# A cross-attention and routed-FFN layer: query weights loaded first, the first batch's preparation in smaller parts, the second batch's preparation later

## The chip, the cores and the metric

One core of a Trainium2 chip runs the whole program in one launch. The metric is device time in microseconds (us) of that core; the median over three runs is compared.

## The reference

The input x has 4 batches of 256 tokens with 128 features, and a context of the same shape. The layer is

```
x   = x + attention(layernorm(x), ctx, ctx)       # 16 heads of 8 features, causal,
                                                  # scores (q.k + relative) / sqrt(8)
x   = x + ffn(layernorm(x))                       # 8 experts 128 -> 256 -> 128, relu,
                                                  # softmax gate, the best 2 of 8, renormalised
```

The relative term of a score is the product of the query with a row of the table Er (256 x 8) that depends on query minus key; the kernel's host part lays this table out as shifted "windows", so that one matmul of contraction 128 adds the key product and the relative product. Everything is float32.

## The kernel before

The attention is cut into 32 **blocks** of 32 queries, eight to each batch; block n of a batch (k = n mod 8) sees 32(k+1) keys. The eight blocks of a batch use two halves of its queries: s = 0 for k = 0 to 3, s = 1 for k = 4 to 7. For each block, TensorE computes the scores (`scores`, L855 the products, L864 the causal mask), VectorE takes the maxima (`maxima`, L1325 and L1329), ScalarE the exponentials (`exponents`, L1166), TensorE turns them (`turn`, L885), VectorE and ScalarE copy the turned block out (`turned_out` L1343, `act_out` L1148), and once a half is complete, TensorE multiplies with the values (`values`, L905).

The moving operand of the scores is `windows`: half of its rows hold table chunks (loads from `in_er`, L584 and L585), the other half the keys kT of the batch, spread by transfers inside the chip (`spread_keys`, L589). Both are issued from SP's queue, the first batch's in this order: three table chunks, the rest of x, spread 1 and 2, table chunk 3-4, spread 3 and 4, table chunk 5-7 in one piece (672 KB each half), spread 5, 6 and 7. The chunk and the spread of k must have landed before block k of batch 0.

The stationary operand is `q_mix`: each query expanded so that one matmul serves eight heads. It is made of two parts. The "rows" part: the queries q_sb are multiplied with a row mask into `q_expand` (`expand`, L677 on POOL; `expand0`, L1304 on VectorE for the first half of batch 0), turned by TensorE (steps ROWS_0 to ROWS_3, L817) and copied out (ScalarE L1131 and L1134; for batch 0 partly VectorE, `second_half_rows`, L1310). The "heads" part: the turned queries qT are multiplied with a head mask into q_mix (`heads`, L685 on POOL, 1024 columns a call; `heads0`, L1316 on VectorE for the first half of batch 0). From batch 2 on, the heads part is a set of small transfers.

The preparation of a batch is a list of steps. For batch 0: LN_T (turn x, L775), Q (queries, L781), Q_T (turn them, L800), KV (values, L769), ROWS_0 to ROWS_3. For b > 0: K_LN_T (keys, and turned x, L786 and L788), V_Q (values and queries, L792 and L795), Q_T, ROWS_0 to ROWS_3. The table `PREP_AT` says after which block each step of a batch is done; each engine's program walks the 32 blocks in order, and takes its share of the steps at that block, so the order on every engine is fixed when the kernel is written. In the kernel before, the steps of batch 1 lie at blocks 0 to 6, one each. `keep_clock` puts dummy matmuls (L1048) on TensorE between the first steps.

POOL's program is a fixed list too: memsets, the power of 2 numbers for the first rows (L667), expand(1), heads(0, 1), a power (L707), expand(2), heads(1, 0), expand(3), heads(1, 1), another power, and so on; expand(2) and expand(3) are the two halves of batch 1.

Block 4 is the first that reads the second half of batch 0's queries, block 8 the first of batch 1. After the attention come the routed feed-forward of batches 0 and 1 (rows are scattered to slots and 15 slot tiles computed) and the dense one of batches 2 and 3.

## Time and profile before

| what | value |
|---|---|
| median of 3 runs | 173.14 us (172.59, 173.14, 174.33) |
| the profiled execution's own time | 173.77 us |
| its span in the trace | 171.6 us |
| TensorE (PE) busy | 154.7 us, 90% |
| VectorE (DVE) busy | 118.1 us, 69% |
| ScalarE (ACT) busy | 97.6 us, 57% |
| GpSimd (POOL) busy | 74.9 us, 44% |
| granted TensorE clock | 0.999 over the span |

The busy times overlap; only the chain of waits, read for the stretch in question, tells what a microsecond there is worth. A row of the timeline gives start, duration, engine, line, operation and, in brackets, how long the engine sat idle before it and what released it. Matmul ends are modelled, so that the start of the next instruction is the better measure of how long a group of matmuls holds TensorE.

### The profile page before, as it was taken

How to read it: one execution, taken by the hardware profiler on the slowest of the kernel's cores; microseconds unless marked ns; L12 is line 12 of the kernel's file. 1: busy time of each engine (PE TensorE's matmuls, PEld its weight loads, DVE VectorE, ACT ScalarE, POOL GpSimd, SP SyncE). 2: the span in 40 equal slices, each digit the busy share in tenths (PEclk: the TensorE clock that was granted, in tenths of full speed). 3: DMA queues.
4: the chain of work that ended last, by engine and by line, in shares of the span. 5: the costliest groups of instructions: out<-in, count | busy, mean ns of one | idle time of the engine just before them, and what ended most of it. 6: DMA issues, size and time to landing. Idle time of an engine off the chain costs nothing.

```text
span 171.6 us, 4790 instructions
## 1 busy us (share of the span) xinstructions
PE 154.7 (90%) x1754; PEld 129.0 (75%) x1755; DVE 118.1 (69%) x392; ACT 97.6 (57%) x266; POOL 74.9 (44%) x80
## 2 busy tenths in 40 slices
PE   6887797999999999998988797888899999999993
PEld 3456576778887788886877685577799999889992
DVE  2398974486978597977699888947289436635722
ACT  2384686894596793596783645474435435335350
POOL 8139599820355500547844406777510007720000
PEclk9999999999999999999999999999999999999999
DMA  5869999998893699412896158899932211211101
GB/s 147 251 149 245 219 191 225 190 237 186 256 306 34 50 240 201 89 12 17 145 246 164 46 141 240 276 303 277 373 104 61 61 52 31 61 31 34 51 12 31
DMA packets 34887, 25.68 MB, mean 150 GB/s; under 512 B 13648, under 2 KB 31040, under 8 KB 34736
## 3 DMA queue, kind: packets, MB, share of 16 engines
q1 hardware_dynamic: 32896, 22.49, 53.3%
q0 software_dynamic: 1376, 2.14, 6.1%
q10 hardware_dynamic: 592, 0.74, 1.3%
q8 instruction: 14, 0.23, 0.6%
q14 instruction: 9, 0.07, 0.1%
HBM read 11.59 MB, written 4.13 MB: 92 GB/s over the span
## 4 chain that ended last, share of the span: by engine, by line
PE 54%; DVE 21%; DMA 7%; POOL 7%; issue 6%; ACT 2%; SPq 0%; DVEq 0%; POOLq 0%
PE sc L855 11%; PE sc L1040 8%; PE sc L1025 8%; PE pt L885 7%; DVE probsT L1343 5%; POOL ctxT L726 4%; DMA kT<-slot_in,row_at 4%; PE pt L985 3%; PE prep_ps L817 3%; DMA wqkv<-in_wqkv 2%; PE sc L971 2%; DVE neg_max L1329 2%; PE tile_ps L905 2%; ACT probs L1166 1%; DVE q_sb L1295 1%
## 5 line engine op out<-in xcount | busy, mean ns | idle before, releaser
L1166 ACT ACTIVATE probs<-sc,neg_max 128x32 f32<-128x32 f32 (+7 forms) x128 | 39.4, 378 | 29.5 <-DVE neg_max L1329 15.9
L855 PE MATMUL sc<-windows,q_mix 128*64 128x128 f32 (+7 forms) x512 | 41.1, 299 | 1.9 <-issue 1.2
L855 PEld LDWEIGHTS sc<-windows,q_mix 128*64 128x64 f32 x512 | 26.6, 137 | 9.9 <-issue 5.2
L1343 DVE COPY probsT<-pt 128x512 f32<-128x512 f32 (+3 forms) x48 | 24.4, 508 | 8.0 <-PE pt L885 7.3
L885 PE MATMUL pt<-wide,probs 128*128 128x128 f32 (+3 forms) x172 | 25.7, 282 | 3.6 <-ACT probs L1166 3.6
L677 POOL TENSOR_TENSOR q_expand<-q_sb,wide 128x512 f32<-128x512 f32 x14 | 15.4, 1120 | 27.9 <-DVE v_one L1288 22.2
L885 PEld LDWEIGHTS pt<-wide,probs 128*128 128x128 f32 (+3 forms) x172 | 17.8, 131 | 9.2 <-ACT probs L1166 5.3
L1203 ACT ACTIVATE hT<-sc,packed 128x256 f32<-128x256 f32 x32 | 13.4, 470 | 16.8 <-PE sc L1025 16.8
L1542 DVE SCALAR_TENSOR_TENSOR x<-sc,gates,x 128x128 f32<-128x128 f32 x32 | 9.7, 346 | 14.1 <-PE sc L1040 14.1
L1040 PEld LDWEIGHTS sc<-packed,hT 128*128 128x128 f32 x128 | 16.7, 191 | 1.0 <-ACT hT L1203 0.2
L1329 DVE TENSOR_REDUCE neg_max<-sc 128x4 f32<-128x128 f32 (+7 forms) x32 | 16.1, 502 | 1.7 <-PE sc L864 1.3
L1040 PE MATMUL sc<-packed,hT 128*128 128x128 f32 x128 | 17.0, 275 | 0.0
L1025 PE MATMUL sc<-xn2T,packed 128*128 128x256 f32 x64 | 16.7, 384 | 0.0
L1325 DVE TENSOR_REDUCE neg_max<-sc 128x2 f32<-128x256 f32 (+4 forms) x20 | 11.1, 553 | 5.8 <-PE sc L864 5.7
L757 POOL DMA_INDIRECT ctxT<-slot_out,result_at x8 | 7.7, 963 | 15.4 <-DMA slot_out<-xT 13.2
L864 PE MATMUL sc<-mask_bf 128*64 128x64 bf16 x128 | 12.8, 193 | 0.0
L905 PE MATMUL tile_ps<-probsT,v_one 128*32 128x128 f32 x384 | 12.1, 275 | 0.4 <-DVE attn L1351 0.4
L685 POOL TENSOR_TENSOR q_mix<-qT,wide 64x1024 f32<-64x1024 f32 x6 | 12.3, 2047 | 0.5
L1025 PEld LDWEIGHTS sc<-xn2T,packed 128*128 128x128 f32 x64 | 10.9, 191 | 1.1
L1148 ACT ACTIVATE probsT<-pt 32x512 f32<-32x512 f32 (+3 forms) x16 | 9.5, 592 | 3.9 <-PE pt L885 3.7
L905 PEld LDWEIGHTS tile_ps<-probsT,v_one 128*32 128x32 f32 x384 | 10.0, 110 | 1.6 <-issue 1.3
L697 POOL TENSOR_TENSOR rstd<-var_eps,minus_half 128x2 f32<-128x2 f32 x4 | 2.8, 711 | 18.4 <-DVE var_eps L1359 13.8
(187 smaller groups left out, 262.1 us busy)
## 6 DMA issues: line engine op xcount, KB each, us to landing
packed<-in_packed SPq DMA_DIRECT2D x4, 514.0 KB
windows<-kT SPq DMA_DIRECT2D x8, 256.0 KB
slot_in<-zeros SPq DMA_DIRECT2D x1, 2048.0 KB, 9.5
q_mix<-in_packed SPq DMA_DIRECT2D x7, 257.0 KB, 3.3
windows<-kT SPq DMA_DIRECT2D x8, 224.0 KB, 4.6
windows<-kT SPq DMA_DIRECT2D x8, 192.0 KB
windows<-in_er SPq DMA_DIRECT2D x2, 672.0 KB, 9.4
windows<-in_packed SPq DMA_DIRECT2D x5, 257.0 KB, 3.3
```

Source lines behind the costliest of these rows:

```text
L677: last = pool.tensor_tensor(*expand_operands(s, half), ALU.mult)
L685: pool.tensor_tensor(*heads_operands(b, s, half, 0, P // ROWS), ALU.mult).then_inc(heads_ready, 1)
L855: pe.matmul(sc[n % 2][HP * half:HP * (half + 1), g, 0:keys], q_mix[:, b % 2, half, s, group, :, :].rearrange("p h r -> p (h r)"), windows[ ...
L864: mm = pe.matmul(sc[n % 2][HP * half:HP * (half + 1), g - 1:g + 1, keys - BLOCK:keys], mask_bf[:, 0:HP], masks.rearrange("p (g c) -> p g c ...
L885: mm = pe.transpose(pt[unit % 2][0:m * keys, i * P:(i + 1) * P], probs[:, n % 3, m * i * pitch(n) + key0:m * i * pitch(n) + key0 + m * key ...
L905: mm = pe.matmul(tile_ps[VW * q:VW * (q + 1), P * m:P * (m + 1)], v_one[:, 2 * b + c, 4 * m + q, :], probsT[:, s + c, 4 * m + q, :], start ...
L1025: mm = pe.matmul(h_ps[i % 2][:, c, :], packed[:, e, P * c:P * (c + 1)], tok, start=True, stop=True)
L1040: mm = pe.matmul(o_ps[i % 2][:, s, :], hT[:, (i + PAIRS) % HT_BUFS, c, s * P:(s + 1) * P], packed[:, e, HID + D * c:HID + D * (c + 1)], st ...
L1166: last = act.activation(probs[:, n % 3, g * pitch(n):g * pitch(n) + keys], sc[n % 2][:, g, 0:keys], ACT.Exp, bias=neg_max[:, n % 4, g:g + 1])
L1203: last = act.activation(hT[:, (i + PAIRS) % HT_BUFS, c, :], h_ps[i % 2][:, c, :], ACT.Relu, bias=packed[:, e, 2 * HID + c:2 * HID + c + 1])
L1329: dve.tensor_reduce(neg_max[:, n % 4, g0:], sc[n % 2][:, g0:, 0:keys], AX.X, ALU.max, negate=True).then_inc(max_ready, 1)
L1343: last = dve.tensor_copy(out, src)
```

## The change

Nothing is computed differently; the order of the first 40 us is.

- SP loads the query weights as a transfer of their own, ahead of the key and value weights; TensorE centres them and computes Q before the keys of batch 0.
- Table chunks 3 to 7 are loaded one by one, each just ahead of the spread of its k. Of x and the context only the rows of batch 1 are loaded at the start; those of batches 2 and 3 are issued from SP's queue at n == 2 of its loop.
- On VectorE, `expand0` is four instructions of 256 columns for two of 512, with a semaphore after each two; `heads0` is done in three pieces (groups 0-3, 4-7, 8-15) in place of two (0-3, 4-15), the last one after the maxima of block 0, as is the copy of the values (KV).
- On POOL, heads(0, 1) is split: groups 0-3 (`first_heads`) after expand(1), the rest (768 columns a call) after expand(2). heads(1, 0) moves behind expand(3). Block 4 waits for the first part, block 5 for the rest.
- The steps of batch 1 move from blocks 0 to 6 to blocks 2, 2, 3, 4, 5, 6, 7. ROWS_2 and ROWS_3 of batch 0 move from after block 0 to after block 1. qT is double.
- The zeros of `probsT` (2 x 2048 columns) are written by VectorE at its very start instead of by ScalarE; those of `v_one` (2944 columns on POOL before) half by ScalarE, half by POOL later in four pieces. Four dummy matmuls after block 0 are dropped.

```diff
-WARM = (6, 2, 0, 2, 2, 0, 4, 4)
-ER_CHUNKS = ((0, 1), (1, 2), (2, 3), (3, 5), (5, PER_BATCH))
+WARM = (6, 2, 0, 2, 2, 0, 4)
+ER_FIRST = 3
 PREP_AT = [[] for n in range(BLOCKS)]
+FIRST_PREP = (2, 2, 3, 4, 5, 6, 7)
 for _b in range(1, B):
     for _i, _step in enumerate(STEPS):
-        PREP_AT[PER_BATCH * (_b - 1) + _i].append((_b, _step))
+        PREP_AT[FIRST_PREP[_i] if _b == 1 else PER_BATCH * (_b - 1) + _i].append((_b, _step))
...
-            sp.dma_start(wqkv[:, :], t["wqkv"]).then_inc(wqkv_loaded, 16)
+            sp.dma_start(wqkv[:, 0:D], t["wqkv"][:, 0:D]).then_inc(wq_loaded, 16)
+            sp.dma_start(wqkv[:, D:], t["wqkv"][:, D:]).then_inc(wqkv_loaded, 16)
...
-            for k0, k1 in ER_CHUNKS[:3]:
-                er_load(k0, k1)
-            sp.dma_start(x_sb[:, 2:TILES, :], x_in[:, 2:TILES, :]).then_inc(rest_loaded, 16)
+            for k in range(ER_FIRST):
+                er_load(k)
+            sp.dma_start(x_sb[:, 2:4, :], x_in[:, 2:4, :]).then_inc(rest_loaded, 16)
             sp.wait_ge(k0_copied, 1)
             spread_keys(0, 1)
             spread_keys(0, 2)
-            er_load(*ER_CHUNKS[3])
-            spread_keys(0, 3)
-            spread_keys(0, 4)
-            er_load(*ER_CHUNKS[4])
-            for k in range(5, PER_BATCH):
+            for k in range(ER_FIRST, PER_BATCH):
+                er_load(k)
                 spread_keys(0, k)
...
+                if n == 2:
+                    sp.dma_start(x_sb[:, 4:TILES, :], x_in[:, 4:TILES, :]).then_inc(late_loaded, 16)
+                    sp.dma_start(ctxT[:, 2 * S:B * S], t["ctxT"][:, 2 * S:B * S]).then_inc(late_loaded, 16)
...
-            pool.memset(v_one[:, :, :, DH + 1:VW], 0.0).then_inc(filled, 1)
...
+            def first_heads():
+
+                for half in range(2):
+                    pool.tensor_tensor(*heads_operands(0, 1, half, 0, GROUPS), ALU.mult).then_inc(heads_first, 1)
+                    pool.wait_ge(heads_first, half + 1)
...
-            pool.wait_ge(heads0_ready, 1)
+            pool.wait_ge(heads0_ready, 2)
             expand(1)
-            heads(0, 1)
...
             first_power(1, 2, 4)
+            first_heads()
...
                 expand(2 * b)
                 if b == 1:
-                    heads(1, 0)
+                    heads(0, 1, GROUPS)
                 expand(2 * b + 1)
                 if b == 1:
+                    heads(1, 0)
                     heads(1, 1)
                     first_power(2, 4, TILES)
+                    for u in range(TILES // 2, TILES):
+                        pool.memset(v_one[:, u, :, DH + 1:VW], 0.0).then_inc(v_zeroed, 1)
...
+                    else:
+                        pe.wait_ge(rest_loaded, 32)
+                        pe.wait_ge(rows_copied, 3)
+                        pe.wait_ge(half2_copied, 2)
...
+                    elif n == FIRST_BLOCK[1]:
+                        pe.wait_ge(heads_first, 2)
...
+                elif n == FIRST_BLOCK[1] + 1:
+                    pe.wait_ge(heads_ready, 2)
...
-            pe.wait_ge(wqkv_loaded, 16)
+            pe.wait_ge(wq_loaded, 16)
             pe.wait_ge(centre_ready, 1)
             pe.matmul(sc[0][:, 2, 0:D], centre[:, :], wqT[:, :], start=True, stop=True).then_inc(wq_done, 1)
+            prep(0, Q)
+            pe.wait_ge(wqkv_loaded, 16)
             pe.wait_ge(ctx_loaded, 16)
             pe.matmul(k0_ps, wkT[:, :], ctxT[:, 0:S], start=True, stop=True).then_inc(k0_done, 1)
...
+            act.activation(v_one[:, 0:TILES // 2, :, DH + 1:VW], zeros[:, 0:1].unsqueeze(2).unsqueeze(3).to_broadcast(
+                [P, TILES // 2, H, VW - DH - 1]), ACT.Copy).then_inc(v_zeroed, 1)
...
+            for c in (0, 2):
+                dve.memset(probsT[:, c, :, :], 0.0).then_inc(probs_zeroed, 1)
...
             second_half_rows(1)
-            dve.wait_ge(k0_copied, 1)
-            prep_out(0, KV)
-            heads0(GROUPS, P // ROWS)
+            heads0(GROUPS, 2 * GROUPS)
             for n in range(BLOCKS):
                 maxima(n)
                 if n == 0:
-                    second_half_rows(2)
-                    second_half_rows(3)
+                    prep_out(0, KV)
+                    heads0(2 * GROUPS, P // ROWS)
+                    dve.wait_ge(rest_loaded, 32)
+                    variances(2, 4)
...
+                if n == 1:
+                    second_half_rows(2)
+                    second_half_rows(3)
                 if n == LATE_VARIANCES:
+                    dve.wait_ge(late_loaded, 32)
                     variances(4, TILES)
```

TensorE, from the preparation of batch 1 to block 2 (scores of block 1 are 64 columns wide, of block 2 96), the kernel before:

```order
L786 MATMUL prep_ps<-ctxT,wqkv 128x256 [waits rest_loaded]
L788 MATMUL prep_ps<-wide,x_sb 128x128 x2
L855 MATMUL sc<-windows,q_mix 64x64 [waits spread_1,er_loaded_1,heads0_ready]
L855 MATMUL sc<-windows,q_mix 64x64 x3
L864 MATMUL sc<-mask_bf 64x2x32 x2
L855 MATMUL sc<-windows,q_mix 64x64 x4
L864 MATMUL sc<-mask_bf 64x2x32 x2
L885 MATMUL pt<-wide,probs 128x128 [waits exp_done]
L792 MATMUL prep_ps<-wqkv,ctxT 128x128 [waits prep_copied]
L792 MATMUL prep_ps<-wqkv,ctxT 128x128
L795 MATMUL prep_ps<-wqc,xT 128x128 x2
L855 MATMUL sc<-windows,q_mix 64x96 [waits exp_done,spread_2,er_loaded_2]
```

The same steps in the changed kernel, where they follow the scores of block 2 and the turning of block 1 (L906) and stand ahead of block 3 (128 columns; L804, L806, L810, L813 and L879 are what L786, L788, L792, L795 and L855 were):

```order
L906 MATMUL pt<-wide,probs 128x128 [waits exp_done]
L906 MATMUL pt<-wide,probs 128x128
L804 MATMUL prep_ps<-ctxT,wqkv 128x256 [waits half2_copied,rows_copied,rest_loaded]
L806 MATMUL prep_ps<-wide,x_sb 128x128 x2
L810 MATMUL prep_ps<-wqkv,ctxT 128x128 [waits prep_copied]
L810 MATMUL prep_ps<-wqkv,ctxT 128x128
L813 MATMUL prep_ps<-wqc,xT 128x128 x2
L879 MATMUL sc<-windows,q_mix 64x128 [waits exp_done,spread_3,er_loaded_3]
```

The two steps moved two blocks back, and now stand directly behind one another, with no block's scores between them.

POOL, from expand(1) on, the kernel before (q_expand is `expand`, q_mix is `heads`, rstd is a power):

```order
L677 TENSOR_TENSOR q_expand<-q_sb,wide 128x8x64 [waits prep_copied,heads0_ready,const_loaded]
L677 TENSOR_TENSOR q_expand<-q_sb,wide 128x8x64
L685 TENSOR_TENSOR q_mix<-qT,wide 64x1024 [waits prep_copied,expanded]
L685 TENSOR_TENSOR q_mix<-qT,wide 64x1024 [waits heads_ready]
L707 TENSOR_TENSOR rstd<-var_eps,minus_half 128x2 [waits var_ready,heads_ready]
L677 TENSOR_TENSOR q_expand<-q_sb,wide 128x8x64 [waits prep_done,prep_copied]
L677 TENSOR_TENSOR q_expand<-q_sb,wide 128x8x64
L685 TENSOR_TENSOR q_mix<-qT,wide 64x1024 [waits prep_copied,expanded]
L685 TENSOR_TENSOR q_mix<-qT,wide 64x1024 [waits heads_ready]
```

And in the changed kernel (L682 is `expand`, L696 `first_heads`, L690 `heads`, L717 the power):

```order
L682 TENSOR_TENSOR q_expand<-q_sb,wide 128x8x64 [waits prep_copied,heads0_ready,const_loaded]
L682 TENSOR_TENSOR q_expand<-q_sb,wide 128x8x64
L717 TENSOR_TENSOR rstd<-var_eps,minus_half 128x2 [waits var_ready,expanded]
L696 TENSOR_TENSOR q_mix<-qT,wide 64x256
L696 TENSOR_TENSOR q_mix<-qT,wide 64x256 [waits heads_first]
L682 TENSOR_TENSOR q_expand<-q_sb,wide 128x8x64 [waits prep_done,prep_copied,heads_first]
L682 TENSOR_TENSOR q_expand<-q_sb,wide 128x8x64
L690 TENSOR_TENSOR q_mix<-qT,wide 64x768 [waits prep_copied,expanded]
L690 TENSOR_TENSOR q_mix<-qT,wide 64x768 [waits heads_ready]
```

Three quarters of heads(0, 1) went from behind expand(1) to behind expand(2), which waits for the queries of batch 1.

## Rows read from the trace of the kernel before

**Rows 1.** The page, the chain that ended last, by engine.
```profile
PE 54%; DVE 21%; DMA 7%; POOL 7%; issue 6%; ACT 2%; SPq 0%; DVEq 0%; POOLq 0%
```

**Rows 2.** Timeline of PE: start us, us, what; block 5's first scores.
```profile
27.78 0.87 PE L855 MATMUL sc<-windows,q_mix 128*64 128x192 f32 x8 [1.25 <-issue]
```

**Rows 3.** Timeline of SP's queue: the spreads of k = 5 and later.
```profile
16.03 10.87 SPq L589 DMA_DIRECT2D windows<-kT  x10
```

**Rows 4.** The spreads of the first 45 us by their line.
```profile
DMA to landing us min/median/max: 2.1/5.1/11.7
```

**Rows 5.** The chain of waits in order of time, blocks 5 to 8.
```profile
31.42 0.44 PE prep_ps L817 x4
...
38.05 0.35 PE sc L855 x8
```

**Rows 6.** Timeline of POOL: the start, expand(1), expand(2) and heads(1, 0).
```profile
0.74 0.63 POOL L659 MEMSET zeros<- 128x640 bf16 x1 [0.29 <-POOLq L1666]
...
1.74 2.61 POOL L664 MEMSET v_one<- 128x2944 f32 x1
...
11.30 2.86 POOL L677 TENSOR_TENSOR q_expand<-q_sb,wide 128x512 f32<-128x512 f32 x2 [5.48 <-DVE q_mix L1316]
...
21.31 2.09 POOL L677 TENSOR_TENSOR q_expand<-q_sb,wide 128x512 f32<-128x512 f32 x2 [1.63 <-DVE v_one L1288]
23.48 3.97 POOL L685 TENSOR_TENSOR q_mix<-qT,wide 64x1024 f32<-64x1024 f32 x2
```

**Rows 7.** Timeline of VectorE, 8 to 22.4 us.
```profile
8.01 0.61 DVE L1295 SCALAR_TENSOR_TENSOR q_sb<-pt,rstd,bq_scaled 128x128 f32<-128x128 f32 x2 [1.93 <-PE pt L781]
8.65 1.29 DVE L1304 TENSOR_TENSOR q_expand<-q_sb,wide 128x512 f32<-128x512 f32 x2
...
10.31 0.85 DVE L1316 TENSOR_TENSOR q_mix<-qT,wide 64x256 f32<-64x256 f32 x2
...
12.30 2.68 DVE L1316 TENSOR_TENSOR q_mix<-qT,wide 64x768 f32<-64x768 f32 x2
15.01 0.29 DVE L1329 TENSOR_REDUCE neg_max<-sc 128x4 f32<-128x128 f32 x1
15.22 0.67 DVE L1310 COPY q_mix<-tile_ps 64x512 f32<-64x512 f32 x1
...
16.93 0.48 DVE L1271 TENSOR_SCALAR kT<-prep_ps,wqkv 128x256 f32<-128x256 f32 x1 [0.44 <-PE prep_ps L788]
...
17.66 0.47 DVE L1550 BATCH_NORM_STATS2 stats<-x_sb 128x6 f32<-128x128 f32 x2
...
18.76 0.41 DVE L1329 TENSOR_REDUCE neg_max<-sc 128x4 f32<-128x256 f32 x1
19.09 1.17 DVE L1343 COPY probsT<-pt 32x128 f32<-32x128 f32 x4
20.29 0.61 DVE L1295 SCALAR_TENSOR_TENSOR q_sb<-prep_ps,rstd,bq_scaled 128x128 f32<-128x128 f32 x2
...
21.15 0.55 DVE L1329 TENSOR_REDUCE neg_max<-sc 128x4 f32<-128x384 f32 x1
21.61 0.84 DVE L1343 COPY probsT<-pt 64x256 f32<-64x256 f32 x2
```

**Rows 8.** Timeline of PE, 6 to 18.4 us.
```profile
6.27 1.20 PE L1059 MATMUL sc<-ctxT,wqkv 128*128 128x256 f32 x2
7.28 0.62 PE L781 MATMUL pt<-wqc,xT 128*128 128x128 f32 x4
...
12.76 0.42 PE L855 MATMUL sc<-windows,q_mix 128*64 128x32 f32 x8 [0.60 <-ACT q_mix L1131]
...
13.28 0.20 PE L864 MATMUL sc<-mask_bf 128*64 128x64 bf16 x2
...
16.07 0.59 PE L786 MATMUL prep_ps<-ctxT,wqkv 128*128 128x256 f32 x2
...
17.80 0.71 PE L792 MATMUL prep_ps<-wqkv,ctxT 128*128 128x128 f32 x4
```

More of the change, by code:

```diff
@@ L427, in prep_bank @@
                     ROWS_1: sc[1][:, 2:4, :].rearrange("p g n -> p (g n)"),
-                    ROWS_2: tile_ps, ROWS_3: pt[1]}[step]
+                    ROWS_2: prep_ps, ROWS_3: tile_ps}[step]
         def turned_operands(n, c):
@@ L452, in heads_operands @@
             shape = [HP, g1 - g0, HALF, ROWS]
-            q = qT[rows, s, ROWS * g0:ROWS * g1].rearrange("p (g r) -> p g r", r=ROWS)
+            q = qT[rows, b % 2, s, ROWS * g0:ROWS * g1].rearrange("p (g r) -> p g r", r=ROWS)
             mask = head_mask[rows, HALF * half:HALF * (half + 1)]
@@ L461, in head_operands @@
             return (q_mix[rows, b % 2, h // HALF, :, :, h % HALF, :].rearrange("p s g r -> p (s g) r"),
-                    qT[rows, :, :].rearrange("p s (g r) -> p (s g) r", r=ROWS))
+                    qT[rows, b % 2, :, :].rearrange("p s (g r) -> p (s g) r", r=ROWS))
         def rows_operands(b, i, half):
@@ L481, in build @@
         const_loaded = sem("const_loaded")
-        er_loaded = {k0: sem(f"er_loaded_{k0}") for k0, _ in ER_CHUNKS}
+        er_loaded = [sem(f"er_loaded_{k}") for k in range(PER_BATCH)]
         mask_loaded = sem("mask_loaded")
         wqkv_loaded = sem("wqkv_loaded")
+        heads_first = sem("heads_first")
+        v_zeroed = sem("v_zeroed")
+        late_loaded = sem("late_loaded")
+        wq_loaded = sem("wq_loaded")
         ctx_loaded = sem("ctx_loaded")
@@ L1054, in _ @@
             keep_clock(WARM[1])
-            pe.wait_ge(wqkv_loaded, 16)
+            pe.wait_ge(wq_loaded, 16)
             pe.wait_ge(centre_ready, 1)
             pe.matmul(sc[0][:, 2, 0:D], centre[:, :], wqT[:, :], start=True, stop=True).then_inc(wq_done, 1)
+            prep(0, Q)
+            pe.wait_ge(wqkv_loaded, 16)
             pe.wait_ge(ctx_loaded, 16)
             pe.matmul(k0_ps, wkT[:, :], ctxT[:, 0:S], start=True, stop=True).then_inc(k0_done, 1)
-            for i, step in enumerate((Q, Q_T, KV, ROWS_0, ROWS_1)):
+            keep_clock(WARM[2])
+            for i, step in enumerate((Q_T, KV, ROWS_0, ROWS_1)):
                 prep(0, step)
-                keep_clock(WARM[2 + i])
+                keep_clock(WARM[3 + i])
             for n in range(BLOCKS):
                 scores(n)
-                if n == 0:
-                    prep(0, ROWS_2)
-                    prep(0, ROWS_3)
                 if n in VALUES_AT:
                     values(VALUES_AT[n])
-                if n == 0:
-                    keep_clock(WARM[-1], sc[1])
                 if n in PREP_FIRST:
@@ L1076, in _ @@
                     turn(m)
+                if n == 1:
+                    prep(0, ROWS_2)
+                    prep(0, ROWS_3)
                 if n not in PREP_FIRST:
@@ L1223, in _ @@
                 exponents(n)
-                if n == 0:
+                if n == 1:
                     rows_out(0, 2)
                     rows_out(0, 3)
-                    act.activation(probsT[:, 2, :, :].rearrange("p h q -> p (h q)"), nothing, ACT.Copy
-                                   ).then_inc(probs_zeroed, 1)
                 for b, step in PREP_AT[n]:
@@ L1302, in expand0 @@
                 dve.wait_ge(prep_copied, copied_count(0, Q))
-                for half in range(2):
-                    last = dve.tensor_tensor(*expand_operands(0, half), ALU.mult)
-                last.then_inc(expanded0, 1)
+                for h0 in (0, 4):
+                    for half in range(2):
+                        last = dve.tensor_tensor(*[v[:, h0:h0 + 4] for v in expand_operands(0, half)], ALU.mult)
+                    last.then_inc(expanded0, 1)
             def second_half_rows(i):
```

52 lines of the change are left out of this document (23 added, 29 removed).

## The prediction

> **What bounds the kernel now.** I read the page's chain first: more than half of it is TensorE [rows 1]. But the change touches only the first 40 us, so I went on to the timeline there. Two facts decide. First, TensorE idles 1.25 us before block 5, at 27.78 us, and no engine released it [rows 2]: its exponentials were long done, and what remains of its waits is a transfer. The spreads of k = 5 to 7 were issued from 16.03 us on, behind 1.3 MB of table [rows 3], and the slowest spread of this stretch took 11.7 us to land [rows 4]: 16.03 + 11.7 = 27.7 us. **Block 5 waits for DMA.** Second, from there to block 8 at 38 us the chain is TensorE without a gap [rows 5]. So whatever moves block 5 moves the end by as much, and what happens in blocks 0 to 4 counts only as far as it reaches block 5. The change takes the DMA wait away: the table now comes in pieces of 192 KB and less a half, and 512 KB of x and context come later. Ahead of spread 5 there are 1.4 MB fewer of 5.1 MB; at the same pace (5.1 MB in 27.7 us, 0.18 a us) it lands some 7 us earlier. I ask what is late next.
>
> **The start.** Before, Q (L781) stood behind the key matmul (L1059) and started at 7.28 us [rows 8]. Now it is held by VectorE, whose queue opens with two memsets of 2048 columns. No row shows a memset of VectorE. From its reductions of 128 and 384 columns, 0.29 and 0.55 us [rows 7], a column costs 1.0 ns, so 2.2 us each; POOL's memset of 2944 columns gives 0.89 ns, 1.8 us each [rows 6]; at half a column's time they would be 1.1 us. I take 2.2 twice: from 0.7 us (POOL's first memset is at 0.74 [rows 6]) to 5.1 us. Then the centring constant 0.2, the variances 1.1 (17.66 to 18.76 [rows 7]) and the copy of turned x 0.4: Q at about 6.8 us, 0.5 us earlier than before, perhaps 0.3 after the slow clock of this stretch (L1059 took 1.20 us for what L786 did in 0.59 [rows 8]). The Trainium skill, in "VectorE: DVE Perf Modes", section "Zero memsets can be issued as uint32 (trn2)", says that a memset takes a cycle an element whatever the type, which would be an estimate of 2.13 us each: a reason against putting them in front of this chain, and near my value. With the lower bound Q would be held by the weights' centring instead, and start at most 0.4 us sooner. `expand0` in four instructions costs four times 0.43 (0.85 for two of 256 columns) for 1.29 before, 0.4 more [rows 7], but its first half is out sooner. Block 0 started at 12.76 us, released by ScalarE's third rows copy [rows 8]; that chain moves by 0.3 to 0.4 us. **Block 0: 12.4 us.** ScalarE loses two 2048-column copies and gains one of 1472; all lie in its waits, at nothing.
>
> **VectorE's queue to the queries of batch 1.** From here VectorE has no gap, so I add it up. Block 0's scores end 0.7 us after their start (12.76 to 13.48 [rows 8]): 13.1. Maxima 0.3; values of batch 0, a read of 256 columns, 0.4; `heads0` of 512 columns twice: 1.3 if alone (as L1304), 1.8 beside POOL's expand(1), by 2.68 us for 768 columns in that company, while POOL's own pair took 2.86 there and 2.09 alone [rows 6, 7]. POOL's expand(1) now starts at 12.9 us, so 1.8. Variances 1.1, maxima of block 1 0.35, the four turned copies 1.2, two rows copies at 0.65, maxima of block 2 0.45, turned copies 0.85, keys and turned x until TensorE has V_Q 0.85 (16.93 to 17.80 [rows 7, 8]). Sum 8.6: **V_Q starts at 21.7 us**, against 17.80. TensorE's K_LN_T needs the rows copies only and was done by 19.5; TensorE then stands two us, with block 3 queued behind V_Q. V_Q to VectorE 1.2 us (0.73 for four passes, 7.28 to 8.01 [rows 7, 8], and 0.45 for four more), then 1.0 until POOL takes it up (20.29 to 21.31 [rows 6, 7]): **POOL's expand(2) starts at 23.9 us**, against 21.31.
>
> **What is late next.** On POOL expand(2) takes 2.1 us, and now three quarters of heads(0, 1) are queued behind it: 768 of 1024 columns of 3.97 us, 3.0 us [rows 6]. Block 5 waits for these: 23.9 + 2.1 + 3.0 + 0.1 = **29.1 us, 1.3 us later** than 27.78. Blocks 3 (22.8) and 4 (24.7) are a little late as well but hide under this. POOL itself idled before 23.9 with the inputs of that heads work ready since 10 us.
>
> **After block 5.** The steps of batch 1 lie one block further back from here: TensorE has ROWS_1, ROWS_2 and ROWS_3 between block 5 and block 8 where it had two of them: 0.44 us more on the chain [rows 5]. Each of these has its cover: expand(3) ends near 35.2 us for ROWS_2 near 35.7; heads(1, 0), 4 us, ends at 39.2, and block 8 comes at 27.78 + 10.2 + 1.75 = 39.7 us. If POOL were 0.5 us slower it would be the bound. The late loads land near 33 us by their bytes, the variances of batches 2 and 3 ask at 36. POOL's memsets of v_one fall at 44 us, where POOL idled before; nothing.
>
> **Sum:** +1.3 and +0.45, **+1.75 us**. The profiled execution took 173.77 us, so 175.5 beside it; the median of the three runs is 173.14, 0.6 lower, and I give **174.9 us**. Ends of the unknown terms: `heads0` alone instead of in company -0.5, faster memsets and start -0.4, small sums rounded up -0.4: +0.5. The other way contention in other places and POOL as the bound of block 8: +3.
>
> **Rivals.**
> 1. *VectorE's stretch is shorter and the removed DMA wait pays (faster).* Place: V_Q's queries of batch 1. From expand(2) starting before 22.1 us on (1.75 us sooner than I have it) the kernel gains, and a microsecond for each further one, until blocks 3 and 4 have no gap. If it starts at 20.3: 1.8 us gained, 171.3. For it: the old wait was real and block 1's maxima do come 2 us earlier than 18.76. Against: 8.6 us of row durations on one engine and 5.1 on POOL are hard to shrink. 0.14.
> 2. *The delays cancel (no change).* The POOL chain ends within half a microsecond of 27.78, or the extra ROWS step falls into idle time: 173.1 to 173.9. For it: each of my terms is rounded up a little. 0.20.
> 3. *TensorE's clock falls.* The granted clock reads 1.00 throughout, but the level of 1.2 GHz shows in L1059 beside L786 [rows 8]. Four dummy matmuls go, and there are now gaps of two us at 19.5 and at 27 us; before the longest between blocks was 1.25. If it falls in one, the matmuls of the next stretch take twice as long, some 1.5 us for each time: 177 to 178. The Trainium skill, "TensorE: Matmul & The Clock Gate", section "What's actually happening", says that the clock goes to half after an idle stretch; by that rule this change loses more than I sum. Against it the clock stayed up after the 1.25 us. 0.12.
> 4. *My forecast*, +0.5 to +3: 0.54.
>
> **How the numbers follow.** About 1% (1.7 us) is what a measurement here tells from no change. My forecast lies on that line: half of its 0.54 and rival 3 and a little of the forecast's upper part give slower 0.44; the other part and rival 2 give same 0.42; faster 0.14. Range: the bounds +0.5 and +3 leave 0.46 out; extended through rival 2 down to 172.6 and through most of rival 3 up to 177.4 it leaves out 0.2.
>
> **What would show it.** In the changed trace: V_Q (L810) at 21 to 22.5 us; expand(2) (L682, second pair) released by the values' copy near 23.9; block 5 (L879, 192 columns) released by POOL's q_mix (L690), not by a transfer; block 8 near 39.7. If block 5 starts before 27.3 us, or is again released by nothing that an engine did, the forecast fails at that step. If matmuls of 256 columns take 0.6 us each after 20 us, rival 3 holds.

## The result: 179.4 us, 3.8% slower

The changed kernel took 179.39 us (median of 4, 178.98 to 181.09), the kernel before, timed beside it, 172.87 us: a ratio of 1.038 with a 95% interval of 1.030 to 1.046. I had forecast 174.9 us and at most 177.4. It is slower, as the likelier part of the forecast said, but by 6.5 us where I had summed 1.75, and the time lies outside the range. Here and below a median is over all executions of a kernel, while a ratio leaves out executions that lie over 1.5% above the fastest of their kernel.

The profiled execution took 181.09 us, the slowest of the four, and 1.7 above their median. Its page, in 40 slices of 4.5 us:

```profile
span 179.3 us, 4805 instructions
...
PEclk9999659998589999999999999999999999999999
...
PE 53%; DVE 24%; DMA 6%; issue 4%; ACT 4%; POOL 4%; SPq 3%; DVEq 0%; POOLq 0%
```

Two things are to be read here. DMA keeps its part of the chain (6% against 7% in [rows 1]). And the granted clock, full everywhere before, has two dips, at 18 to 27 us and at 40 to 49 us. I then read off when each block's first scores start on TensorE, before and after: block 0 12.76 and 12.09, block 3 21.66 and 23.63, block 5 27.78 and 30.12, block 8 37.98 and 40.76, **block 9 40.92 and 48.51**, block 16 63.14 and 71.34, block 31 108.95 and 117.27. So the loss is +2.3 at block 5, +2.8 at block 8, +7.6 at block 9 and +8.2 from block 16 on. It is made in two places, and the larger is between blocks 8 and 9. The rows of blocks 8 and 9 in the kernel before, and of block 8 in the changed one (its block 9 is shown below):

```profile
37.98 0.42 PE L855 MATMUL sc<-windows,q_mix 128*64 128x32 f32 x8
...
40.92 0.45 PE L855 MATMUL sc<-windows,q_mix 128*64 128x64 f32 x8
```

```profile
40.76 0.42 PE L879 MATMUL sc<-windows,q_mix 128*64 128x32 f32 x8
```

A caution on the first number: four traces of kernels whose start is that of the kernel before have block 0 at 11.81 (`a2_dma_var_late`), 12.03 (`b_rows3_late`), 12.24 (`a_dma_only`) and 12.76 us (before). So a difference of 0.7 us at block 0 shows nothing, and counted from each kernel's own block 0 the loss at block 5 is 3.0 us and not 2.3.

**First place, up to block 5.** The timelines of TensorE, VectorE and POOL (start us, us long, what; in brackets the idle time before it and what ended it):

```profile
1.24 1.76 DVE L1579 MEMSET probsT<- 128x2048 f32 x1 [1.24 <-PEq L1689]
3.38 1.76 DVE L1579 MEMSET probsT<- 128x2048 f32 x1 [0.38 <-issue]
5.06 0.16 DVE L1581 TENSOR_SCALAR centre<-wide 128x128 f32<-128x128 f32 x1
...
6.56 0.68 PE L795 MATMUL pt<-wqc,xT 128*128 128x128 f32 x4 [0.46 <-DVE xT L1286]
...
12.09 0.42 PE L879 MATMUL sc<-windows,q_mix 128*64 128x32 f32 x8 [0.60 <-ACT q_mix L1156]
...
21.62 1.22 PE L810 MATMUL prep_ps<-wqkv,ctxT 128*128 128x128 f32 x4 [1.50 <-DVE xT L1294]
22.64 1.06 PE L813 MATMUL prep_ps<-wqc,xT 128*128 128x128 f32 x4
...
24.81 2.09 POOL L682 TENSOR_TENSOR q_expand<-q_sb,wide 128x512 f32<-128x512 f32 x2 [5.92 <-issue]
26.98 3.09 POOL L690 TENSOR_TENSOR q_mix<-qT,wide 64x768 f32<-64x768 f32 x2
...
30.12 0.87 PE L879 MATMUL sc<-windows,q_mix 128*64 128x192 f32 x8 [0.88 <-POOL q_mix L690]
```

VectorE's queue hands the turned x of batch 1 over at 21.6 us and V_Q follows (I had 21.7). Block 5, released by nothing an engine did in [rows 2], is now released by POOL's `q_mix`, the rest of heads(0, 1) behind expand(2). But V_Q's two groups take 1.22 and 1.06 us where L792 took 0.71 in [rows 8]: the matmuls run at 1.2 GHz (granted clock 0.50 from 20 to 24 us, below).

**Second place, block 8 to block 9.** The late context is asked for at 31.72 (row of SP's queue) and lands at 37.45:

```profile
31.72 0.53 SPq L627 DMA_DIRECT2D ctxT<-in_ctxT  x1
...
37.45 0.87 DVE L1570 BATCH_NORM_STATS2 stats<-x_sb 128x6 f32<-128x128 f32 x4 [0.19 <-DMA ctxT<-in_ctxT]
...
38.77 1.59 DVE L1575 TENSOR_SCALAR var_eps<-mean_var 128x4 f32<-128x4 f32 x1
...
40.28 0.68 DVE L1345 TENSOR_REDUCE neg_max<-sc 128x2 f32<-128x512 f32 x1
...
40.99 0.84 ACT L1191 ACTIVATE probs<-sc,neg_max 128x256 f32<-128x256 f32 x2 [1.51 <-DVE neg_max L1345]
...
43.66 0.59 ACT L1159 ACTIVATE q_mix<-prep_ps 64x512 f32<-64x512 f32 x1
...
44.40 1.19 PE L804 MATMUL prep_ps<-ctxT,wqkv 128*128 128x256 f32 x2 [2.91 <-ACT q_mix L1159]
45.81 1.91 PE L906 MATMUL pt<-wide,probs 128*128 128x128 f32 x8
...
48.51 0.70 PE L879 MATMUL sc<-windows,q_mix 128*64 128x64 f32 x8
```

Read it as a chain. VectorE does the variances of batches 2 and 3 ahead of block 7's maxima, so these come at 40.28. ScalarE has waited 1.51 us for them; its exponentials, a turned copy and then the copies of ROWS_3 follow, the last at 43.66. K_LN_T of batch 2, which shares a bank with ROWS_3 and stands at the head of block 8's steps, waits 2.91 us for that copy. And when TensorE goes on, everything takes twice as long: the turning 1.91 us, for 1.09 at full clock. The clock by stretch (the fourth column from the right is POOL's, then the clock, the DMA share, GB/s):

```profile
20.00:24.00 4.00, 2.50 (x13) 2.15 (x14) 1.79 (x5) 1.02 (x4) 0.00 (x0) 0.50 1.05 225
24.00:28.00 4.00, 4.00 (x44) 3.52 (x42) 2.82 (x8) 1.25 (x4) 3.11 (x3) 0.70 1.10 219
...
40.00:44.00 4.00, 1.48 (x28) 1.20 (x26) 2.35 (x5) 2.97 (x7) 2.73 (x6) 0.94 1.06 228
44.00:48.00 4.00, 3.60 (x15) 3.35 (x16) 1.09 (x3) 0.84 (x4) 0.00 (x0) 0.50 0.12 26
```

So three suspects stand for the second place: the late inputs and the variances, the extra step (ROWS_3 now at block 7), and the clock.

### The profile page after: what moved, and what is told of

It reads as the page before. It is cut to its first block, busy times and chain, and to the rows that moved or that the text cites. A ratio compares the mean times of both kernels' runs of the same rounds, so it can differ in the third digit from the quotient of the medians.

```text
span 179.3 us, 4805 instructions
## 1 busy us (share of the span) xinstructions
PE 158.2 (88%) x1751; PEld 132.1 (74%) x1751; DVE 122.9 (69%) x398; ACT 95.7 (53%) x265; POOL 72.8 (41%) x85
## 3 DMA queue, kind: packets, MB, share of 16 engines
q0 software_dynamic: 1376, 2.14, 6.1%
## 4 chain that ended last, share of the span: by engine, by line
PE 53%; DVE 24%; DMA 6%; issue 4%; ACT 4%; POOL 4%; SPq 3%; DVEq 0%; POOLq 0%
PE sc L879 9%; PE sc L1064 8%; PE sc L1049 8%; PE pt L906 6%; DVE probsT L1363 5%; PE pt L1009 4%; POOL ctxT L737 4%; PE tile_ps L929 3%; DMA ctxT<-in_ctxT 3%; PE sc L995 3%; DMA ctxT<-slot_in,row_at 3%; DVE neg_max L1349 2%; SPq L595 2%; DVE probsT L1579 2%; ACT probs L1191 2%
## 5 line engine op out<-in xcount | busy, mean ns | idle before, releaser
L879 PE MATMUL sc<-windows,q_mix 128*64 128x128 f32 (+7 forms) x512 | 42.3, 307 | 1.6 <-POOL q_mix L690 0.9
L879 PEld LDWEIGHTS sc<-windows,q_mix 128*64 128x64 f32 x512 | 27.5, 142 | 9.9 <-issue 3.8
L906 PE MATMUL pt<-wide,probs 128*128 128x128 f32 (+3 forms) x172 | 27.0, 292 | 5.2 <-ACT probs L1191 5.2
L682 POOL TENSOR_TENSOR q_expand<-q_sb,wide 128x512 f32<-128x512 f32 x14 | 14.6, 1065 | 33.9 <-DVE v_one L1307 22.3
L906 PEld LDWEIGHTS pt<-wide,probs 128*128 128x128 f32 (+3 forms) x172 | 19.0, 137 | 10.7 <-ACT probs L1191 6.7
L690 POOL TENSOR_TENSOR q_mix<-qT,wide 64x1024 f32<-64x1024 f32 (+1 forms) x6 | 10.8, 1800 | 0.5
```

The source lines that it names most:

```text
L682: last = pool.tensor_tensor(*expand_operands(s, half), ALU.mult)
L879: pe.matmul(sc[n % 2][HP * half:HP * (half + 1), g, 0:keys], q_mix[:, b % 2, half, s, group, :, :].rearrange("p h r -> p (h r)"), windows[ ...
L906: mm = pe.transpose(pt[unit % 2][0:m * keys, i * P:(i + 1) * P], probs[:, n % 3, m * i * pitch(n) + key0:m * i * pitch(n) + key0 + m * key ...
```

## Experiments

Each ratio is to the kernel before on the same chip, with its 95% interval.

### The transfers alone, and ROWS_3 alone, on the kernel before

`a_dma_only`: table chunk by chunk, inputs of batches 2 and 3 late, nothing else.

```diff
-ER_CHUNKS = ((0, 1), (1, 2), (2, 3), (3, 5), (5, PER_BATCH))
+ER_CHUNKS = tuple((k, k + 1) for k in range(PER_BATCH))
...
+                if n == 2:
+                    sp.dma_start(x_sb[:, 4:TILES, :], x_in[:, 4:TILES, :]).then_inc(late_loaded, 16)
+                    sp.dma_start(ctxT[:, 2 * S:B * S], t["ctxT"][:, 2 * S:B * S]).then_inc(late_loaded, 16)
...
                 if n == LATE_VARIANCES:
+                    dve.wait_ge(late_loaded, 32)
```

> The kernel before with only the transfers of the change: table chunks one by one, x and context of batches 2 and 3 loaded later from SP's queue. Theory (the loss of the change comes from waits in the order of POOL, TensorE and ScalarE, not from transfers): block 5 no longer waits for a transfer and starts near 26.6 us instead of 27.78, so about 1.2 us faster than before, 171.7. Rival (the late loads or the finer chunks cost something themselves, since the changed kernel's variances waited for the late context): no gain or slower, above 173.

Measured: 176.05 us, ratio 1.013 (1.004 to 1.022): slower, as the rival had it. Block 5 at 25.94, 1.8 us earlier than before, block 8 at 36.15, and then 7.73 us to block 9.

```profile
36.93 0.87 DVE L1552 BATCH_NORM_STATS2 stats<-x_sb 128x6 f32<-128x128 f32 x4 [3.84 <-DMA ctxT<-in_ctxT]
...
41.13 1.97 PE L887 MATMUL pt<-wide,probs 128*128 128x128 f32 x8 [3.25 <-ACT probs L1168]
```

The removed DMA wait was real. Of the 1.84 us at block 5, 0.52 stood there at block 0 already (12.24 for 12.76, with an unchanged start), so the wait was worth 1.3 us, the idle time of [rows 2]. But here VectorE waits 3.84 us for the late context, TensorE then 3.25 us, and it comes back at half clock (0.50 from 40 to 44 us). The executions tell the wait from the clock: the one whose mean granted clock was 1.00 took 173.77 us, two at 0.98 and 0.99 took 175.87 and 176.24. So in that one execution the waits without a fall cost 1.0 us net against the kernel before, and the fall cost the others 2.1 to 2.5 more.

`b_rows3_late`: the kernel before with the one step moved.

```diff
-        PREP_AT[PER_BATCH * (_b - 1) + _i].append((_b, _step))
+        PREP_AT[PER_BATCH * (_b - 1) + _i + (_b == 1 and _step == ROWS_3)].append((_b, _step))
```

> The kernel before with one step moved: ROWS_3 of batch 1 after block 7 instead of block 6, as in the change. Theory (K_LN_T of batch 2 at block 8 waits until ScalarE has copied ROWS_3, which now stands behind the exponentials of block 7): TensorE idles about 2 us ahead of L786 at 38.6 us, and the kernel is 1.5 to 2.5 us slower, more if the clock falls in the gap. Rival (the step's place is harmless, the wait in the changed kernel only came from VectorE's late maxima): within 0.5 us of before.

Measured: 175.12 us, ratio 1.012 (1.008 to 1.016): one step one block later costs 2 us, in a kernel whose inputs were all there. Block 8 stands at 37.37, block 9 at 43.52, 6.15 us for 2.94.

```profile
38.99 0.59 ACT L1134 ACTIVATE q_mix<-prep_ps 64x512 f32<-64x512 f32 x1
...
39.72 0.92 PE L786 MATMUL prep_ps<-ctxT,wqkv 128*128 128x256 f32 x2 [1.64 <-ACT q_mix L1134]
...
40.86 1.91 PE L885 MATMUL pt<-wide,probs 128*128 128x128 f32 x8
```

The same wait for ScalarE's copy, 1.64 us, and the same slow turning behind it. Of the ten executions the four whose mean clock rounds to 1.00 took 173.76, 173.80, 174.24 and 175.40 us, five others at 0.99 took 174.53 to 175.42. By their medians (174.02 and 175.15) the wait without a fall costs 1.2 us, and the fall 1.1 on top. Both suspects cost something alone.

### Taking the causes out of the changed kernel, one at a time

`c_var_late`: the variances of batches 2 and 3 one block later.

```diff
-LATE_VARIANCES = 6
+LATE_VARIANCES = 7
```

> The changed kernel with the variances of batches 2 and 3 after block 7's maxima instead of ahead of them. They held VectorE from 37.45 to 40.36 us, 1.59 us of it in one tiny instruction beside POOL's heads. Theory: the exponentials of block 7 and the copy of ROWS_3 come about 1.4 us sooner, TensorE's wait of 2.9 us ahead of K_LN_T shrinks to about 1.5, and if the clock then holds the kernel gains 1.4 to 4 us over the changed one: 175.5 to 178. Rival (the wait comes from ROWS_3's place alone): 0 to 0.5 us gained.

Measured: 177.26 us, ratio 1.026 (1.019 to 1.033), 2.1 us less than the changed kernel. The two intervals overlap a little, but the slowest of its four executions (178.47) is faster than the fastest of the changed kernel (178.98). Block 8 to block 9 takes 4.48 us for 7.75.

```profile
42.96 0.67 PE L804 MATMUL prep_ps<-ctxT,wqkv 128*128 128x256 f32 x2 [1.63 <-ACT q_mix L1159]
...
43.68 1.04 PE L906 MATMUL pt<-wide,probs 128*128 128x128 f32 x8
```

1.63 us of the wait is left, as long as in `b_rows3_late`, and the clock did not fall behind it this time.

`d_dummies8`: 12 matmuls that nobody reads ahead of K_LN_T of batch 2.

```diff
+                if n == PER_BATCH:
+                    pe.wait_ge(pv_copied, 1)
+                    keep_tile(12)
                 if n in PREP_FIRST:
```

> The changed kernel with 12 dummy matmuls of 512 columns (about 2.6 us at the fast clock) put into TensorE's wait ahead of K_LN_T of batch 2 at block 8. The wait itself stays. Theory: the clock stays at its upper level through 42 to 50 us and the kernel gains what the slow stretch costs, about 2 us over the changed one: 177.4. Rival (the clock's fall lies in other waits and costs nothing): within 0.5 us of the changed kernel, 179.4.

Measured: 179.17 us, ratio 1.036 (1.030 to 1.043).

```profile
44.49 0.67 PE L804 MATMUL prep_ps<-ctxT,wqkv 128*128 128x256 f32 x2 [0.22 <-ACT q_mix L1167]
...
45.22 1.04 PE L906 MATMUL pt<-wide,probs 128*128 128x128 f32 x8
```

In the stretch it did what the clock theory says: K_LN_T starts as late as before (44.49 for 44.40), but at full speed, and block 9 comes 5.77 us after block 8 instead of 7.75. That puts a price of 2.0 us on the slow clock in this pair of profiled executions, and at block 31 the one with the dummies is 2.7 us ahead (114.58 for 117.27). In the medians it is hardly to be seen (0.2 us, inside the interval). The mean clocks suggest why: the profiled execution of the changed kernel had 0.962, its others 0.970 to 0.977, all four of this kernel 0.979 to 0.981. The profiled one was the hardest hit, and so it probably overstates what a fall cost in the usual one. For the median this run decides nothing.

`e_heads_early`: the rest of heads(0, 1) goes ahead of expand(2) on POOL, into the time in which POOL idled.

```diff
             first_heads()
+            heads(0, 1, GROUPS)
...
-                if b == 1:
-                    heads(0, 1, GROUPS)
                 expand(2 * b + 1)
```

> The changed kernel with the rest of heads(0, 1) on POOL directly behind its first part, ahead of expand(2) and so not behind the queries of batch 1. Theory: block 5 no longer waits for POOL and starts about 1 us earlier, near 29.1, released by TensorE's own work on block 4; but block 7's maxima stay behind the late context (landed at 37.4), so that little of it reaches the end: 0 to 0.8 us faster than the changed kernel. Rival (what moves block 5 moves the end by as much, as my prediction had it): 1 us faster.

Measured: 179.05 us, ratio 1.035 (1.027 to 1.043). Block 5 comes at 29.51 instead of 30.12, and the end does not move by more than the interval. The one line had a second effect: POOL's other heads end at 37.36 instead of 40.33, and the last instruction of the variances takes 0.17 us for 1.59. TensorE's wait ahead of K_LN_T is 2.46 us for 2.91.

`ec_heads_var`: both, `e_heads_early` and `c_var_late`.

> The changed kernel with both: the rest of heads(0, 1) early on POOL and the variances after block 7's maxima. Theory: block 5 near 29.1, and the 1 us now passes block 8: 1 us faster than with the variances alone (177.26), 3 faster than the changed kernel: 176.3. What is left against before is then ROWS_3's copy ahead of K_LN_T of batch 2 and the slow clock of 20 to 26 us. Rival (the two overlap): no faster than 177.

Measured: 177.37 us, ratio 1.028 (1.024 to 1.033), no better than `c_var_late` alone. The profile shows why: block 5 is at 28.31 and block 8 at 38.96, 1.65 us earlier than in `c_var_late`, but block 9 at 45.05 is level with its 45.09.

```profile
41.31 0.83 PE L803 MATMUL prep_ps<-ctxT,wqkv 128*128 128x256 f32 x2 [1.62 <-ACT q_mix L1158]
...
42.35 1.91 PE L905 MATMUL pt<-wide,probs 128*128 128x128 f32 x8
```

The wait is the same to a hundredth (1.62 and 1.63 us); in one kernel the clock fell behind it, in the other not.

`h_ceg`: `ec_heads_var`, and K_LN_T of batch 2 no longer ahead of block 8's turning but behind it, so that the turning covers ScalarE's copy.

```diff
-PREP_FIRST = {PER_BATCH * _b for _b in range(1, B - 1)}
+PREP_FIRST = {PER_BATCH * _b for _b in range(2, B - 1)}
```

> The changed kernel with three moves of order and no added matmul: the variances of batches 2 and 3 asked for behind block 7's maxima instead of block 6's, POOL's rest of heads(0,1) ahead of expand(2), and K_LN_T of batch 2 behind the turning at block 8. Together with the earlier kernel that has the first two (177.37 us) and the one that has all three and 15 added matmuls at blocks 1 and 2 (172.89 us), this one says which of the two additions saved the 4.5 us. Theory that the turn at block 8 decides: the turning covers ScalarE's copy, the 1.5 to 2.9 us gap ahead of K_LN_T is gone, the clock does not fall at 40 to 46, block 8 to block 9 takes 3.6 us, median 173.5 to 174.5. Rival, the clock at 20 to 26 us decides: what happens there is what leaves the later stretch short of time, block 8 to block 9 takes about 6 us as before, median 176.5 to 177.5.

Measured: 174.73 us, ratio 1.014 (1.008 to 1.019). This one line takes 2.6 us away. The wait of 1.62 us becomes two of 0.32 and 0.21, block 8 to block 9 takes 3.60 us for 6.09, and one dip of the clock is left.

```profile
PEclk9999969999999999999999999999999999999999
...
40.25 1.09 PE L905 MATMUL pt<-wide,probs 128*128 128x128 f32 x8 [0.32 <-ACT probs L1190]
41.56 0.67 PE L803 MATMUL prep_ps<-ctxT,wqkv 128*128 128x256 f32 x2 [0.21 <-ACT q_mix L1158]
```

`h_all`: `h_ceg` with 8 and 7 unread matmuls at blocks 1 and 2, where TensorE was nearly idle.

```diff
                 if n == 1:
                     prep(0, ROWS_2)
                     prep(0, ROWS_3)
+                    keep_clock(8, sc[0])
...
                         prep(b, step)
+                        if (b, step) == (1, K_LN_T):
+                            keep_clock(7, sc[1])
```

> The changed kernel with four mends: heads(0, 1) early, the variances after block 7's maxima, TensorE's turning of block 7 ahead of K_LN_T of batch 2, and 8 + 7 dummy matmuls in TensorE's waits at blocks 1 and 2 to hold the clock. Theory: the clock stays up from 16 to 27 us, block 5 starts near 28.2, and TensorE's wait at block 8 falls under 1 us: 173 to 174.5, near before. Rival (the clock in the first 27 us costs nothing because VectorE's queue is the bound there): no faster than the version with two mends.

Measured: 172.89 us, ratio 1.001 (0.998 to 1.005): all of the loss is gone, and slightly more than I expected. The dip is gone too, V_Q's groups take 0.71 and 0.61 us, block 5 is at 26.90 for 28.57.

```profile
21.56 0.71 PE L809 MATMUL prep_ps<-wqkv,ctxT 128*128 128x128 f32 x4 [0.19 <-DVE xT L1296]
...
26.90 0.87 PE L878 MATMUL sc<-windows,q_mix 128*64 128x192 f32 x8
```

Work that computes nothing saved 1.8 us.

`f_dummies_start`: the same 15 matmuls in the changed kernel, with nothing else mended.

> The changed kernel with 8 matmuls that nobody reads behind ROWS_3 of block 1 and 7 behind K_LN_T of block 2, and nothing else. Clock theory: in the changed kernel TensorE stands idle or nearly so from 16 to 24 us, the granted clock is 0.50 from 20 to 24 and 0.70 from 24 to 28, and the V_Q group at 21.62 takes 1.22 us where the full clock gives 0.71. With the matmuls the clock stays at full speed there, V_Q's two groups take 0.71 and 0.61, block 3 comes at 22.6 to 23.0 instead of 23.63 and block 5 at 29.1 to 29.6 instead of 30.12 (-0.5 to -1.0). The fall at 42 to 50 is a separate one and stays, so the end moves by at most the same: 178.3 to 179.0. Rival, the added matmuls stand in the way: whatever they save is paid by the steps queued behind them, block 5 at 30.1 or later, median 179.4 or more.

Measured: 178.24 us, ratio 1.033 (1.028 to 1.038). That is 1.15 us less than the changed kernel, with overlapping intervals and overlapping executions, so the gain is not shown.

```profile
21.64 0.71 PE L810 MATMUL prep_ps<-wqkv,ctxT 128*128 128x128 f32 x4 [0.19 <-DVE xT L1297]
...
23.91 2.09 POOL L682 TENSOR_TENSOR q_expand<-q_sb,wide 128x512 f32<-128x512 f32 x2 [5.00 <-issue]
...
29.22 0.87 PE L879 MATMUL sc<-windows,q_mix 128*64 128x192 f32 x8 [2.17 <-POOL q_mix L690]
...
29.95 1.50 PE L879 MATMUL sc<-windows,q_mix 128*64 128x192 f32 x8
```

With the clock held, the forecast's sum comes out to a tenth: expand(2) at 23.9, block 5 at 29.2. Two small errors cancel in that: block 0 came 0.3 us earlier than forecast, and the stretch from there to expand(2) took 11.8 us for 11.5. But the wait for POOL ahead of block 5 is now 2.17 us, and the clock falls there instead: block 5's second half takes 1.50 us for 0.85, and 30 to 32 us reads 0.50. Block 6 is at 34.79, later than in the changed kernel (34.13). My expectation that the fall at 42 to 50 would stay was wrong: block 8 to block 9 took 4.48 us here. The wait ahead of K_LN_T was 1.63 us for 2.91, as the last instruction of the variances took 0.31 us for 1.59, and the clock stayed up behind it. The falls are not fixed to their places; they move.

### Is there something in it: the parts of the change that pay

`a2_dma_var_late`: the transfers on the kernel before, with the variances one block later.

> The kernel before with the transfers of the change, and the variances of batches 2 and 3 after block 7's maxima. With the transfers alone block 5 started 1.84 us earlier, but VectorE then stood 3.84 us until the late context had landed at 36.9 us, ahead of block 7's maxima. Theory (the late loads cost only by that wait): the maxima no longer wait, block 8 to 9 takes 3 us again and the gain of block 5 reaches the end: 1.5 to 2 us faster than before, about 171.1. Rival (the late transfers hold up the keys of batch 2 or the respreads behind them on SP's queue too): no faster than before.

Measured: **171.14 us**, ratio 0.988 (0.985 to 0.992), faster than both kernels; three of its four executions took 170.46 to 171.17, the fourth 176.28. Block 5 at 25.52, block 8 at 35.73, block 9 at 38.66, 2.93 us later, and the clock at 1.00 throughout. The wait of 3.84 us of `a_dma_only` is down to 0.30.

```profile
36.40 0.87 DVE L1552 BATCH_NORM_STATS2 stats<-x_sb 128x6 f32<-128x128 f32 x4 [0.30 <-DMA ctxT<-in_ctxT]
```

`i_a2_wq_first`: the query weights as a transfer of their own, and Q ahead of the keys' product.

```diff
+            sp.dma_start(wqkv[:, 0:D], t["wqkv"][:, 0:D]).then_inc(wq_loaded, 16)
+            sp.dma_start(wqkv[:, D:], t["wqkv"][:, D:]).then_inc(wqkv_loaded, 16)
...
+            prep(0, Q)
+            pe.wait_ge(wqkv_loaded, 16)
             pe.wait_ge(ctx_loaded, 16)
```

> The kernel before with three parts of the change or its mend: the transfers (table chunk by chunk, inputs of batches 2 and 3 late), the variances asked for behind block 7's maxima, and the query weights as a transfer of their own with Q ahead of the keys' product. The first two alone gave 171.14 us against 172.86. Theory: block 0 waits for the queries' chain, which the split brings forward; in the changed kernel block 0 came at 12.09 instead of 12.76 although VectorE began with 4.3 us of memsets, so here 11.8 to 12.1, and blocks 3 to 8 follow by the same 0.4 to 0.7 us unless the spread of a chunk's keys binds them: median 170.5 to 170.9. Rival: from block 1 on the spreads of the keys and the table chunks set the pace (their queue starts with k0 copied, which Q ahead of the keys' product makes later), block 5 stays at 25.5 or comes later, median 171.1 to 171.6.

Measured: 172.26 us, ratio 0.997 (0.994 to 1.000); my theory missed, the rival held and was still too small. Q did not come sooner (6.33 us, against 6.36 in `a2_dma_var_late`), so loading the query weights first gained nothing here. Block 0 came at 12.44, later than that kernel's 11.81 but within the spread of unchanged starts; block 5 stayed at 25.56; and the context landed 1.3 us later, though its issue was 0.2 us sooner (31.63 for 31.83):

```profile
37.66 0.87 DVE L1557 BATCH_NORM_STATS2 stats<-x_sb 128x6 f32<-128x128 f32 x4 [1.51 <-DMA ctxT<-in_ctxT]
```

`j_loads_earlier`: the same with the late transfers one step of SyncE's loop earlier.

```diff
-                if n == 2:
+                if n == 1:
                     sp.dma_start(x_sb[:, 4:TILES, :], x_in[:, 4:TILES, :]).then_inc(late_loaded, 16)
```

> The kernel before with the transfers, the variances behind block 7's maxima, and the query weights first with Q ahead of the keys' product (172.26 us), and now the two late transfers issued one step of SyncE's loop earlier, ahead of the two spreads that stand there at 28.44. In the 172.26 us kernel VectorE waits 1.51 us for ctxT at 37.66 and block 8 to block 9 takes 4.08 us, against 0.30 us at 36.40 and 2.93 us in the 171.14 us kernel, while both reach block 8 at 35.7. Theory that the landing of ctxT is the whole difference: issued 1.3 us earlier it lands 1.3 us earlier, VectorE waits 0.3 us or less, block 8 to block 9 takes 2.9 us, median 171.0 to 171.4. Rival, the queues are full and the landing is set by what is in flight: the two transfers just take longer, ctxT still lands at 37 or later, or the spreads pushed back by 3.1 us hold a block of batch 1; median 172 or more.

Measured: 171.36 us, ratio 0.995 (0.992 to 0.998); block 8 at 35.62 and block 9 at 38.66.

```profile
28.75 1.72 SPq L624 DMA_DIRECT2D ctxT<-in_ctxT  x1
...
36.47 0.87 DVE L1557 BATCH_NORM_STATS2 stats<-x_sb 128x6 f32<-128x128 f32 x4 [0.47 <-DMA ctxT<-in_ctxT]
```

The landing moved by 1.2 us for an issue of some 2.9 us sooner (row at 28.75; 31.63 in `i_a2_wq_first`), so half of the rival was there too: the transfer took about 7.7 us. In the profiled executions block 9 came 1.2 us sooner (38.66 for 39.85). The medians differ by 0.9 us, but the two kernels ran on different chips, their ratios to the kernel before (0.995 and 0.997) have overlapping intervals, and a gain at the end is not shown. Against `a2_dma_var_late` the medians are level (171.36 and 171.14), the ratios are not (0.995 and 0.988, with intervals that just fail to meet); whether the query weights first cost something stays open.

## Why the prediction was wrong

**How the loss adds up.** In the order in which the causes were taken out, the medians are 179.39, 177.26 (the variances one block later), 177.37 (POOL's heads early), 174.73 (K_LN_T behind the turning), 172.89 (TensorE kept busy at blocks 1 and 2): 2.1, 0, 2.6 and 1.8 us, 6.5 in all, just the loss. The shares hold for this order; alone the last gave 1.1 and POOL's heads 0.3, both inside their intervals. The share of the variances contains 1.4 us of their last instruction beside POOL's heads, which `e_heads_early` removed too.

**Right: up to block 5, all but the clock.** The removed DMA wait was real: without it `a_dma_only` gained 1.3 us between blocks 4 and 5. The memsets ahead of Q ended at 5.06 us (I had 5.1), which was luck: they began at 1.24 us for my 0.7 and took 1.76 us each for my 2.2. Q came at 6.56 (6.8), block 0 at 12.09 (12.4), V_Q at 21.62 (21.7), block 5 behind POOL's rest of heads(0, 1), 5.3 us after the start of expand(2) (5.2). That I had Q and block 0 sooner than before proves nothing, since kernels with an unchanged start had Q at 6.36 to 7.28 us. V_Q moved back by one block and K_LN_T by two, not both by two, as the text on the change has it; the sum does not rest on that. What the step missed is V_Q at half clock: 2.1 us to the copy of the queries for 1.2, so expand(2) at 24.8 for 23.9 and block 5 at 30.1 for 29.1. `f_dummies_start`, with the clock held, has 23.9 and 29.2. In the changed program POOL does expand(3) ahead of heads(1, 0), so that expand(3) ended at 32.2 us and heads(1, 0) near 36.3; my 35.2 and 39.2 follow the old order, a slip that cost nothing at block 8.

**Right: the extra step's own time.** From block 5 to block 8 the loss grew from 2.34 to 2.78 us: the 0.44 of [rows 5].

**Wrong: "Each of these has its cover".** I checked for each ROWS step whether its inputs were ready, and not who needs its bank next. With ROWS_3 at block 7, its copy stands behind block 7's exponentials in ScalarE's queue, and K_LN_T of batch 2, the first step of block 8, wants the same bank. `b_rows3_late` shows this alone as a wait of 1.64 us and 2 us at the end, 1.2 of it in executions whose clock stayed up; moving K_LN_T behind the turning took 2.6 us away. The row that I lacked was ScalarE's copy in its queue; the wait `rows_copied` stands in the code of K_LN_T.

**Wrong: "The late loads land near 33 us by their bytes, the variances of batches 2 and 3 ask at 36".** The context landed at 37.4, 5.7 us after its issue at 31.72. What my estimate left out was the queue, which got to it only at 31.7, and a landing as long as that of a spread (5.1 us in [rows 4]), with the DMA engines at a share of 1.1. Then the last, tiny instruction of the variances took 1.59 us for 0.17, beside POOL's heads, a contention that I had priced elsewhere and not here. Together they held block 7's maxima from 38.3 (where they stand in `c_var_late`) to 40.28. One block later cost nothing and gained 2.1 us here, and between `a_dma_only` and `a2_dma_var_late` 4.9 us by the medians, about 4.2 by the ratios.

**Wrong: the chance and the price of rival 3.** I gave TensorE's clock 0.12 at some 1.5 us a time, and took the kernel's survival of one gap of 1.25 us as evidence against it. It fell twice: 0.9 us at block 5 (`f_dummies_start`) and 2.0 us between blocks 8 and 9 (`d_dummies8`), both as read in profiled executions. Even that rival, at 177 to 178, was short, as it priced the clock alone and not the waits that let it fall. The Trainium skill, "TensorE: Matmul & The Clock Gate", section "What's actually happening", says that throttled is the default and that activity releases it; the traces agree, down to 15 matmuls on zeros that made the kernel 1.8 us faster.

**What stays open.** When a wait lowers the clock. The same 1.6 us did in `ec_heads_var` and did not in `c_var_late`; in `f_dummies_start` TensorE was busy for 0.37 us of the stretch from 42 to 44 us and read 1.00 there and after. The same section of the Trainium skill says that the monitor runs free of the kernel's start, so that the point of the change varies. That fits, but no run here set it. The shares of 2.6 and 1.8 us above each mix a wait with a fall that it made likely. Nor did I try the memsets on VectorE or the split `heads0` alone. Between `h_all` and `a2_dma_var_late` 1.75 us remain, 1.4 of them already at block 5 (26.90 and 25.52) and 0.2 of those at block 0; which part of the rest of the start they belong to is not shown.

## What to carry to other kernels

When a step is moved one place back, follow its buffer as well as its inputs: who writes that bank next, and which engine must have emptied it by then. A load that is deferred needs its slack counted from the turn at which its queue really issues it plus the longest landing in that stretch, and its consumer should stand behind the work that the critical engine waits for. On a kernel that TensorE bounds, a new wait of TensorE like the ones here (1.6 to 3.3 us) is to be priced at up to double, since the clock may fall behind it, and turning two instructions round or filling the gap may pay for all of it.
